# VectorE's order in layer 1's closing and opening, stack loads ahead of constants, and index tables read directly, in a two-layer attention kernel

**Trace summary.** The page is one execution under the profiler, slowest core; times in us unless marked ns, Lnnn a source line. Parts: engine busy times, 40 slices in busy tenths (PEclk is TensorE's granted clock), DMA queues, the critical chain, the costliest instruction groups (busy, mean ns, idle before and its releaser), DMA issues. The chain is left out here.

```text
span 5709.0 us, 90743 instructions
## 1 busy us (share of the span) xinstructions
PE 4923.2 (86%) x28783; PEld 2818.7 (49%) x28784; DVE 3913.3 (69%) x7722; ACT 2692.1 (47%) x3563; POOL 950.9 (17%) x754
## 2 busy tenths in 40 slices
PE   8979989995599999999999999999978109999960
PEld 4546647782344444443444344444336108888850
DVE  7757656654388888887888788888836217777743
ACT  2335532222257777676777677777630004444420
POOL 5610002214300101010101010101012450000026
PEclk9989989997789999999999999999977559999985
DMA  6666653216643344333433443333125341121225
GB/s 221 218 174 166 161 143 92 80 45 208 150 72 57 63 73 71 67 47 60 72 59 61 71 72 56 49 68 60 32 81 152 104 133 58 57 82 54 67 78 179
DMA packets 340003, 544.41 MB, mean 95 GB/s; under 512 B 50784, under 2 KB 251967, under 8 KB 337392
## 3 DMA queue, kind: packets, MB, share of 16 engines
q1 hardware_dynamic: 321552, 487.81, 36.4%
q0 software_dynamic: 14768, 50.51, 2.5%
q10 hardware_dynamic: 3264, 0.79, 0.1%
HBM read 271.54 MB, written 187.80 MB: 80 GB/s over the span
## 5 line engine op out<-in xcount | busy, mean ns | idle before, releaser
L1171 DVE TENSOR_REDUCE full_peak<-full_item 128x1 f32<-128x512 f32 (+2 forms) x3392 | 2036.9, 655 | 480.5 <-PE full_item L1238 475.1
L1141 ACT ACTIVATE full_prob<-full_score 128x1024 f32<-128x1024 f32 (+1 forms) x1792 | 1650.9, 961 | 660.4 <-PE full_score L1249 653.4
L1238 PE MATMUL full_item<-full_kst,full_qst 49*128 49x512 f32 (+1 forms) x4096 | 1204.2, 406 | 44.7 <-DVE full_peak L1171 24.1
L1249 PE MATMUL full_score<-full_qst,full_kst 51*128 51x512 f32 (+1 forms) x3328 | 1110.4, 448 | 30.2 <-issue 18.0
L1249 PEld LDWEIGHTS full_score<-full_qst,full_kst 51*128 51x128 f32 (+1 forms) x3328 | 480.3, 183 | 945.9 <-ACT full_prob L1141 603.8
L1263 PE MATMUL full_value<-full_prob,full_vaug 128*17 128x512 f32 x6656 | 888.0, 606 | 0.8 <-ACT full_raw L1128 0.7
L1238 PEld LDWEIGHTS full_item<-full_kst,full_qst 49*128 49x128 f32 x4096 | 630.3, 189 | 188.7 <-DVE full_peak L1171 130.4
L2508 ACT ACTIVATE moe_h<-moe_hbank,moe_b 128x512 f32<-128x512 f32 (+1 forms) x320 | 199.9, 625 | 460.8 <-PE moe_hbank L2601 457.5
L2611 PE MATMUL moe_ybank<-moe_w_both,moe_h_high 128*128 128x512 f32 x1088 | 389.2, 400 | 0.0
L745 DVE TENSOR_REDUCE win_peak<-win_item 128x2 f32<-128x384 f32 x512 | 261.8, 553 | 125.8 <-PE win_item L785 119.0
L719 ACT ACTIVATE win_prob<-win_score 128x768 f32<-128x768 f32 x256 | 207.6, 811 | 268.3 <-PE win_score L799 265.1
(11 more groups left out here) (275 smaller groups left out, 7100.6 us busy)
## 6 DMA issues: line engine op xcount, KB each, us to landing
full_kst<-full_high SPq DMA_DIRECT2D x256, 200.1 KB
full_ctxT<-in_ctxT SPq DMA_DIRECT2D x16, 1601.0 KB
full_kst<-full_low SPq DMA_DIRECT2D x128, 200.1 KB
win_qst<-scratch_q SPq DMA_DIRECT2D x384, 64.0 KB
full_qst<-scratch_q SPq DMA_DIRECT2D x384, 64.0 KB
scratch_xbuf<-ctxp_zero POOLq DMA_DIRECT2D x17, 1024.0 KB, 7.5
scratch_attn<-win_raw SPq DMA_DIRECT2D x64, 256.0 KB, 2.1
scratch_q<-open_parts SPq DMA_DIRECT2D x64, 256.0 KB, 3.5
```

Of the source, the lines that this page charges most:

```text
L1141: nc.scalar.activation(prob[h][(s.par * PAIRS + t) % 2][0:rows, 0:banks, :], score[u % 2][0:rows, 0:banks, :], ACT.Exp, scale=SCALE).then_ ...
L1171: nc.vector.tensor_reduce(peak[s.par][:, hq:hq + len(qts), c], src, AX, ALU.max).then_inc(item_read, 1)
L1238: ins = nc.tensor.matmul(ps[:, at:at + z - a], qst[s.slot][rows, h // 2, qt * P:(qt + 1) * P].bitcast(F32R), kst[s.slot][rows, h // 2, a:z ...
L1249: ins = nc.tensor.matmul(score[u % 2][0:z - a, kt % 2, :], kst[s.slot][rows, h // 2, a:z].bitcast(F32R), qst[s.slot][rows, h // 2, :].bitc ...
```

**Starting point.**

| what | value |
|---|---|
| time, median of three runs | 5701.86 us (5699.85 to 5705.98) |
| the profiled execution, its time and its span | 5711.07 us, 5709.0 us |
| busy share of the span: TensorE, VectorE, ScalarE, GpSimd | 86%, 69%, 47%, 17% |
| opening of layer 1: TensorE's idle before the transposes L2201, over 16 batches, released by centring | 78.8 us |
| closing of layer 1: from one batch's projection L1974 to the next | 4329.50 to 4343.15, 13.65 us |
| opening of layer 1: from one batch's transposes L2201 to the next | 1465.24, 1476.71, 1487.15, 1499.19: 10.44 to 12.04 us |
| opening of layer 1: TensorE's query matmuls L2208, busy over 128, and its transposes | 92.4 us, 23.8 us |
| GpSimd's 128 gathers of combination L2678: busy, idle before them | 125.1 us, 49.2 us |
| GpSimd's 128 scatters of routing L2292: busy, idle before them | 125.0 us, 53.1 us |
| full attention opens: its first load issued, its first key matmul, its first stack load of keys issued | 1515.38, 1527.76, 1548.23 us |
| DMA engines' busy share in the two slices that hold the opening of layer 1, and what they moved | 60%, 208 and 150 GB/s |

**Computes.**

```python
x = x + L0_xattn(layernorm(x), ctx, ctx)     # window of 64 keys behind each query, 16 heads of 16
x = x + L0_ffn(layernorm(x))                 # a recurrence over the rows, then tanh
x = x + L1_xattn(layernorm(x), ctx, ctx, mask)
x = x + L1_ffn(layernorm(x))

def L1_xattn(q, k, v, mask, ...):
    qh, kh, vh = proj(q, W_q, b_q), proj(k, W_k, b_k), proj(v, W_v, b_v)
    scores = einsum('bhqd,bhkd->bhqk', qh, kh) / sqrt(16)
    attn = softmax(where(mask == 0, -1e9, scores))
    return merge_heads(attn @ vh) @ W_o.T + b_o

def L1_ffn(x, Wg, W1, b1, W2, b2):
    gates = softmax(xf @ Wg.T); topw, topi = top_k(gates, 2)
    buf = zeros((8, C + 1, 256)).at[e_ord, pos].add(xf[tok_ord])[:, :C]      # C = 2150
    y = gelu(buf @ W1 + b1) @ W2 + b2
    return sum over k of topw[:, k] * y[e_ord, pos]
```

**Modification.** It makes six edits. The windowed attention's 16 loads of constant rows are issued from ScalarE's queue instead of ahead of the stacks on the sync queue. In the full attention the key weights, the bias and the identity are loaded ahead of the context, the value weights after it with a semaphore of their own, the second context once the first key matmuls are done; a stack's query and bias rows are loaded ahead of the wait for its keys, and GpSimd forms the first low part ahead of the second mask. In the closing VectorE scales the next batch right after the addition. In the opening it centres before it forms the high parts of the batch before. In routing and combination the loops are written out, the indirect DMAs read their offsets in the table itself, and there are four buffers of rows instead of two.

```diff
@@ -624,10 +624,6 @@
         def _(sp):
             sp.dma_start(ident16[:, :], d["ident16"]).then_inc(const_in, 16)
             sp.dma_start(outside[:, :, :], d["outside"]).then_inc(const_in, 16)
-            for i in range(STACKS):
-                for t in (kst[i], qst[i]):
-                    sp.dma_start(t[TERM_ROWS:ROWS, :, :].rearrange("r h k -> r (h k)"), d["ones_rows"]).then_inc(ones_in, 16)
-            sp.wait_ge(ones_in, 32 * STACKS)
 
             def load_values(b, par):
                 sp.dma_start(vraw[par][:, :, :], d["v0"][b].rearrange("(t p) f -> p t f", p=P)).then_inc(value_in, 16)
@@ -707,6 +703,9 @@
                 act.dma_start(qst[s.slot][SHIFT_ROW:ROWS, :, :].rearrange("o h (i q) -> o (h i) q", q=P),
                               shiftT[s.par][0:HQ * PART, :]).then_inc(shift_in[s.slot], 16)
 
+            for i in range(STACKS):
+                for t in (kst[i], qst[i]):
+                    act.dma_start(t[TERM_ROWS:ROWS, :, :].rearrange("r h k -> r (h k)"), d["ones_rows"]).then_inc(ones_in, 16)
             act.wait_ge(ones_in, 32 * STACKS)
             for k in range(2):
                 send_shift(Eighth(0, k))
@@ -984,7 +983,8 @@
         item_full, item_read = sem("item_full"), sem("item_read")
         chain, parts_done = sem("chain"), sem("parts_done")
         attn_out = sems("attn_out", 2)
-        CONSTS = 4
+        value_weights_in = sem("value_weights_in")
+        CONSTS = 3
         STACK_DMAS = 2 * (3 + 3 + 1)
 
         def half(s):
@@ -1001,37 +1001,41 @@
             def load_keep(b):
                 sp.dma_start(keep[:, :], d["keep1"][b].partition_broadcast(P)).then_inc(keep_in, 16)
 
+            sp.dma_start(wk[:, :, :], d["wk1"].rearrange("(c p) n -> p c n", p=P)).then_inc(const_in, 16)
+            sp.dma_start(bk[:, :], d["bk1"]).then_inc(const_in, 16)
+            sp.dma_start(ident[:, :], d["ident"]).then_inc(const_in, 16)
             load_context(0, 0)
             load_keep(0)
-            sp.dma_start(wk[:, :, :], d["wk1"].rearrange("(c p) n -> p c n", p=P)).then_inc(const_in, 16)
-            sp.dma_start(wv[:, :, :], d["wv1"].rearrange("(c p) n -> p c n", p=P)).then_inc(const_in, 16)
-            sp.dma_start(bk[:, :], d["bk1"]).then_inc(const_in, 16)
-            sp.dma_start(ident[:, :], d["ident"]).then_inc(const_in, 16)
+            sp.dma_start(wv[:, :, :], d["wv1"].rearrange("(c p) n -> p c n", p=P)).then_inc(value_weights_in, 16)
             for i in range(4):
                 for m in (0, 64):
                     sp.dma_start(kst[i][m + SHIFT_ROW:m + ROWS, :, :].rearrange("r j k -> r (j k)"),
                                  d["ones1"][0:4 * SK].rearrange("(r f) -> r f", r=2)).then_inc(ones_in, 16)
                     sp.dma_start(qst[i][m + BIAS_ROW:m + BIAS_ROW + 1, :, :].rearrange("r j k -> r (j k)"),
                                  d["ones1"][0:2 * SQ].rearrange("(r f) -> r f", r=1)).then_inc(ones_in, 16)
+            sp.wait_ge(score_full, 1)
+            sp.sem_inc(carry, 1)
             load_context(1, 1)
             sp.wait_ge(ones_in, 256)
 
             def load(s):
                 k, q, into = kst[s.slot], qst[s.slot], stack_in[s.slot]
                 c = s.slot // 2
+                for half_row in range(2):
+                    m = 64 * half_row
+                    srq = d["q1"][s.turn][s.slot]
+                    for at, part in ((0, 0), (HD, 0), (2 * HD, 1)):
+                        sp.dma_start(q[m + at:m + at + HD, :, :],
+                                     srq[part][32 * half_row:32 * half_row + 32].rearrange("(f j) k -> f j k", j=2)).then_inc(into, 16)
+                    sp.dma_start(k[m + BIAS_ROW:m + BIAS_ROW + 1, :, :],
+                                 d["bias1"][s.turn].unsqueeze(0).unsqueeze(0).broadcast_to([1, 2, SK])).then_inc(into, 16)
                 sp.wait_ge(low_done, KC * s.turn + c + 1)
                 sp.sem_inc(carry, 1)
                 for half_row in range(2):
                     m = 64 * half_row
                     rows = slice(64 * (s.slot % 2) + 32 * half_row, 64 * (s.slot % 2) + 32 * half_row + 32)
-                    srq = d["q1"][s.turn][s.slot]
                     for at, part in ((0, high), (HD, low), (2 * HD, high)):
                         sp.dma_start(k[m + at:m + at + HD, :, :], part[c][rows, :]).then_inc(into, 16)
-                    for at, part in ((0, 0), (HD, 0), (2 * HD, 1)):
-                        sp.dma_start(q[m + at:m + at + HD, :, :],
-                                     srq[part][32 * half_row:32 * half_row + 32].rearrange("(f j) k -> f j k", j=2)).then_inc(into, 16)
-                    sp.dma_start(k[m + BIAS_ROW:m + BIAS_ROW + 1, :, :],
-                                 d["bias1"][s.turn].unsqueeze(0).unsqueeze(0).broadcast_to([1, 2, SK])).then_inc(into, 16)
 
             def send_shift(s):
                 sp.wait_ge(item_read, turn_number(s) + 1)
@@ -1086,8 +1090,8 @@
                 nc.gpsimd.tensor_tensor(low[c][:, :], low[c][:, :], high[c][:, :], ALU.subtract).then_inc(low_done, 1)
 
             keep_keys(0, 0, 3)
+            low_of(0, 0)
             keep_keys(0, 1, 7)
-            low_of(0, 0)
             low_of(0, 1)
 
             def window(s, first, left):
@@ -1266,6 +1270,8 @@
                     ins.then_inc(value_done, 1)
 
             for number, what in enumerate(ALL_JOBS):
+                if number == len(JOBS[0]) + len(JOBS[2]):
+                    pe.wait_ge(value_weights_in, 16)
                 job(number, 0, what, 0, 0)
             for it in prologue:
                 item(*it)
@@ -1939,11 +1945,11 @@
             scale(0)
             for n in range(BATCH):
                 add(n)
+                if n + 1 < BATCH:
+                    scale(n + 1)
                 measure(n)
                 if n + 2 < BATCH:
                     invert(n + 2)
-                if n + 1 < BATCH:
-                    scale(n + 1)
                 centre(n)
 
         @block.tensor
@@ -2185,9 +2191,9 @@
             for n in range(BATCH):
                 add(n)
                 measure(n)
+                centre(n)
                 if n > 0:
                     high_parts(n - 1)
-                centre(n)
             high_parts(BATCH - 1)
 
         @block.tensor
@@ -2263,11 +2269,11 @@
             sp.dma_start(before[:, :], d["before"]).then_inc(const_in, 16)
             sp.dma_start(ones16[:, :], d["ones16"]).then_inc(const_in, 16)
 
-            def load(n, par):
-                if not (isinstance(n, int) and n < 2):
-                    sp.wait_ge(scattered[par], 16 * QT * TOPK // 2 * (n - par))
-                sp.dma_start(xn[par][:, :, :], d["xn3"][n].rearrange("(i p) f -> p i f", p=P)).then_inc(xn_in[par], 16)
-            passes(sp, BATCH, load)
+            for n in range(BATCH):
+                k = n % BUFS
+                if n >= BUFS:
+                    sp.wait_ge(scattered[k], 16 * QT * TOPK * (n // BUFS))
+                sp.dma_start(xn[k][:, :, :], d["xn3"][n].rearrange("(i p) f -> p i f", p=P)).then_inc(xn_in[k], 16)
             sp.wait_ge(routed, 1)
             sp.dma_start(d["rows"], row_u[:, :, :].rearrange("p t k -> p (t k)")).then_inc(stored, 16)
             sp.dma_start(d["weights"], weight_t[:, :, :].rearrange("p t k -> p (t k)")).then_inc(stored, 16)
@@ -2277,24 +2283,15 @@
         def _(pool):
             pool.wait_ge(routed, 1)
 
-            def one(n, par):
-                pool.wait_ge(xn_in[par], 8 * (n - par) + 16)
-                at_least(pool, scattered[par], 16 * QT * TOPK // 2 * (n - par))
-                pool.sem_inc(carry, 1)
-                nc.gpsimd.tensor_copy(index[par][:, :],
-                                      to_u[:, :, :].rearrange("p t k -> p (t k)")[:, bass.ds(n * (QT * TOPK), QT * TOPK)]
-                                      ).then_inc(index_done, 1)
-                pool.wait_ge(index_done, n + 1)
-                pool.sem_inc(carry, 1)
+            for n in range(BATCH):
+                pool.wait_ge(xn_in[n % BUFS], 16 * (n // BUFS + 1))
                 for i in range(QT):
                     for k in range(TOPK):
-                        c = i * TOPK + k
-                        pool.indirect_dma_start(d["xbuf"], bass.IndirectOffsetOnAxis(index[par][:, c:c + 1], 0),
-                                                xn[par][:, i, :], None, bounds_check=EXPERTS * SLOTS - 1,
-                                                oob_is_err=False).then_inc(scattered[par], 16)
-            passes(pool, BATCH, one)
-            for i in range(2):
-                pool.wait_ge(scattered[i], 16 * QT * TOPK * BATCH // 2)
+                        pool.indirect_dma_start(d["xbuf"], bass.IndirectOffsetOnAxis(to_u[:, n * QT + i, k:k + 1], 0),
+                                                xn[n % BUFS][:, i, :], None, bounds_check=EXPERTS * SLOTS - 1,
+                                                oob_is_err=False).then_inc(scattered[n % BUFS], 16)
+            for i in range(BUFS):
```

(66 more changed lines are left out.)

**Effect.** Change in run time: -2.3%.

The changed kernel takes 5570.83 us (median of four runs, 5564.91 to 5575.17) against 5702.34 us (5699.85 to 5705.98) for the kernel before in the same comparison: 131.5 us less, a ratio of 0.9768 with a 95% interval of 0.9751 to 0.9785.

What follows compares the result with a forecast made beforehand. The prediction took no single engine to bound the span and priced six places at their own waits: 38, 41, 28, 9 and 5 us, sum 121 us, so 5702 - 121 = 5581, stated as 5585 us, range 5555 to 5625.

Steps and rivals of the forecast that it cites:

- The closing, forecast 38 us: Layer 1's closing: scaling right after the addition removes TensorE's 2.56 us wait; 15 batches at 2.5 us, 38 us.
- The opening, forecast 41 us: Layer 1's opening: centring first overlaps with the matmuls, batches take about 8 us; 2.7 us of 15 batches, 41 us.
- Routing and combination, forecast 28 us: Routing and combination: reading the table directly saves about 0.8 to 1.0 us in 16 passes of both stages, 28 us.
- The openings of the two attentions, forecast 9 and 5 us: Full attention's start: earlier key matmuls and first stack, 9 us; windowed attention: 16 constants leave the sync queue, 5 us.
- Between them the attention's steady state stays.: Attention after its opening: the steady state was to stay as before, with no saving counted.
- The way to a slower end: Crowded DMA engines, late powers, main attention stalled 1 us in each of 64 windows: 5720 us; chance of slower 0.02.

**Why the prediction was right.**

The prediction was 5585 us, 117 us less, with 5555 to 5625 as its range; 5570.83 us was measured. The main cause is the order of VectorE's work in the closing and the opening of layer 1, where TensorE stood and waited for a product that VectorE made late: changed alone, the closing's order brings 44.6 us and the opening's 34.7 us, 79 of 131.5 us.

**The closing, forecast 38 us.** The step said that scaling the next batch right after the addition takes away TensorE's wait of 2.56 us in each batch. It does: the waits came to 39.4 us before and 1.6 us after. It also said that TensorE then sets the pace, at 11.1 us a batch, and that VectorE stays inside it. From the sixth batch on a batch takes 10.25 us, and the stage takes 43.4 us less. The size was a little short, for a reason that the step left out: with the wait gone the granted clock rose from 0.71 to 0.77 in the mean of the stage, and the same matmuls were busy 11.4 us less. Of what the busy time and the wait gave together (49 us) 4.6 us came back: TensorE's waits for the centred rows went from 1.8 to 6.4 us, by two waits of 2.8 and 1.8 us in the first batches.

**The opening, forecast 41 us.** Centring ahead of the high parts of the batch before was to bring batches from 10.4 to 12 us down to about 8 us, by VectorE's own chain, and was then taken at 2.7 us each. The mechanism held: VectorE had waited 84.5 us in the stage for the query products that the high parts need, and with this edit alone it waited 8.7 us. The stage became 40.8 us shorter in the profiled pair, but alone the edit measured 34.7 us, and a batch took 9.1 us in the mean (11.5 before), 2.4 us less and not 2.7. The 8 us was too low mainly by one term: the centring takes 3.40 us and not 2.33 us, since in its new place it meets GpSimd's addition of 2.34 us. One of its four instructions takes up to 2.44 us where the median is 0.40 us, and in the last two batches, where that addition is missing, all four take 1.38 us together and a batch takes 7.5 and 6.7 us, where the others take 8.1 to 10.7. The Trainium skill, "SBUF — State Buffer", section "SBUF: two separate sides", says that a VectorE instruction in a mode that uses two ports and a GpSimd instruction each take the same pair of ports for their whole length, so that the one that starts second waits for all of the other; the trace agrees, with 2.44 us beside an addition of 2.34 us. The sum had priced the edit with 2.7 us and not with the difference to 8 us, so this error took back about 6 us only. With all edits TensorE still waits 55.4 us in the stage for centred rows (before 78.8 us), 25.3 us of it at the start, while VectorE waits 43.5 us, 18.1 us of it for GpSimd's power and 15.7 us at the start: here VectorE and GpSimd set most of the pace.

**Routing and combination, forecast 28 us.** Each pass of eight indirect transfers lost a copy of 0.20 us and the longer start behind it. Alone this measured 25.4 us, about 13 us in routing and 12 in combination; a pass goes from 11.0 to 10.1 or 10.2 us. The size was right; the copies and the loops went together, so the share of each is open.

**The openings of the two attentions, forecast 9 and 5 us.** In the full attention the key matmuls start 4.0 us sooner, as forecast, and the first matmuls on a stack 10.6 us sooner, near the 9 us. In the windowed attention the stack loads went out 9 us sooner, but the first matmul, which waits for the first stack's last query load to land, came only 2.8 us sooner, and alone the edit measured 1.7 us, within the noise. This term missed: it priced what left the queue of issues and not what the transfers still take.

**"Between them the attention's steady state stays."** It did not quite. TensorE pauses where the loop over four batches jumps back, twice in the stage, for 9.46 and 8.59 us before and for 4.4 and 4.2 us after. That is 9 us that the prediction had not seen at all; the full attention's edits alone, which have it too, measured 20.0 us and not 9. Why these edits shorten the pauses stays open; the order of one stack's loads alone left them at 8.9 and 8.5 us. The number came out near by misses on both sides. Over the sum of 121 us stand 11 us of the full attention, 6.6 us that the closing brought beyond its term, and about 5 us that no single edit accounts for; short of it fell the opening (6.3 us), the tables (2.6 us) and the windowed attention (3.3 us). That makes 10.5 us, and the forecast had rounded its own sum of 5581 us up by 4: so the time came out 14 us below it. Each of these single measurements has an interval of 5 to 10 us to either side, so the smaller of them are not sure; the stages' own times bear out those of the closing and the full attention.

The way to a slower end, crowded DMA engines and stalled loads in the 64 windows, did not come: over the opening the DMA engines were busy 83% of the time, up from 70%, and in the full attention's loop TensorE's waits for VectorE stayed at 23 us.

**What to carry to other kernels.**

Where two engines hand work to each other batch by batch, look in one engine's program order for work that nobody waits for soon (a reciprocal for two batches ahead, a part that is only stored) standing ahead of work that the other engine waits for now; moving it adds no work and here gave 79 us. Price the new place as well: what runs on GpSimd at that moment can lengthen an instruction of VectorE, here by 1.07 us in most batches. And for a stage's start, count until the last transfer of what is waited for has landed; here loads that were issued 9 us sooner let the first matmul start 3 us sooner.

**What the runs showed of the hardware.**

Where the full attention's loop jumps back, all compute engines can stand for several microseconds. Before the change TensorE stood for 9.46 us from 2572 on, and VectorE and ScalarE with it; the loads of the mask and the context (800.5 and 1601 KB) had just been issued. Two stretches of 2 us of the kernel before (the columns are: length, busy time of TensorE, its weight loads, VectorE, ScalarE and GpSimd with counts, granted clock, DMA share, GB/s):

```profile
2574.00:2576.00 2.00, 0.00 (x0) 0.00 (x0) 0.00 (x0) 0.00 (x0) 0.00 (x0) 0.50 0.98 347
2576.00:2578.00 2.00, 0.00 (x0) 0.00 (x0) 0.00 (x0) 0.00 (x0) 0.00 (x0) 0.50 1.00 398
```

All compute engines are idle, the DMA engines are full at 347 to 398 GB/s, and the granted clock is at the lower of its two levels (0.50, 1.2 of 2.4 GHz). Around this pause, from 2570 to 2582, the DMA queues also moved two packets of instructions of 16 KB each. After the change, with the same two loads just issued, the queues moved one such packet and the pause was 4.4 us. That the packets are held up behind the data was not tried.
